# One set of small operations for two norms, channels normalised ahead of rows on ScalarE, and the next image turned ahead of the rows on TensorE

## The chip, the cores and the metric

One core of one Trainium2 chip runs the whole kernel, in float32. The metric is the device time of one execution in microseconds (us). PE is TensorE (PEld its weight loads), DVE is VectorE, ACT is ScalarE, POOL is GpSimd, SP is SyncE, which issues most of the DMAs.

## What is computed

The input `x` holds 16 images of 128 channels and 28 x 28 points (784 tokens each). A convolution block is added to it, then a routed feed-forward block is added to the tokens:

```
x = x + conv_block(ln_c(x))          # ln_c: each point normalised over its 128 channels
        # conv_block: 3x3 per channel, scale and shift, relu, channels whose largest value is
        # under 4.0 set to zero; then 1x1 (128 -> 128), scale and shift, relu, same with 0.001
t = to_tokens(x)                     # 12544 rows of 128
t = t + ffn(ln_t(t))                 # ln_t: each row normalised over its 128 values
        # ffn: logits = ln_t(t) @ Wr (8 experts); softmax over all rows; each expert takes its
        # 1024 best rows, gelu MLP 128 -> 512 -> 128, weighted, added back to its rows
x = from_tokens(t)
```

## The kernel before

The first stage, some 210 us, takes the images one after the other through a pipeline of steps. In step n, image n is at its first station, image n-1 at the next, and so on to image n-5. `steps` runs three pairs of steps written out, a loop over four pairs (steps 6 to 13), and four pairs written out to drain. The second stage (a search for each expert's threshold, then the experts, then the sum) is not touched by the change.

Each engine has its own list of instructions, executed in the order of the code; semaphores tie the lists together. `image(pair, u, lag)` gives the image that stands `lag` steps behind. The stations, by the lines of the kernel before:

- PE turns image n into 7 tiles of 112 tokens x 128 channels (`turn_x`, L671, into psA). DVE takes their statistics (`stats`, L933), and seven operations on 112 x 7 numbers make a scale and a shift of them: `moments_a` (L939 to L941), `moments_b` (L945), `moments_c` (L951), a square root on ACT (L502), `inverse` (L956), `shift` (L961). ACT then normalises the 7 tiles (L515, semaphore `s_n1`): below, the **channel norm**.
- PE turns them back into psB (L737, `s_t2`: the **back turn**) and ACT copies them into the padded image in two parts (L538, `s_pad`: the **pads**). PE makes four of the nine taps of the convolution for image n-1 as matmuls, in two halves (L658); DVE adds the other five (L969: `first_tap` on each half, then four `later_tap` on image n-2).
- ACT applies the relu (L487, `first_activation`, image n-2) and a pass that adds up signs to find dead channels (L477, `first_signs`). DVE makes a mask of the weights for image n-3 (L1037, L1045). PE multiplies (L699), ACT applies the second relu (L460) and signs (L468) (`second_activation`, image n-3), DVE masks and adds the residual (L1103, L1109).
- Rows: PE turns image n-4 into rows in psD (L716) and multiplies it with the router's weights (L720): the **row turn** and the **logits**. DVE takes statistics and moments (again L933 to L951), ACT the square root (L528). One step later, image n-5: `inverse`, logits scaled (L1062, L1065), `shift` on DVE, and ACT normalises the rows out of psD (L451, `norm_rows`, `s_n3`): the **row norm**.

There is one psA for turned images, one psB for the back turn and the 1x1 product, one psD for rows. So the row turn of image n-4 has to wait for the row norm of image n-5, which empties psD:

```
before_it = img - 1 if isinstance(img, int) and img > B - 3 else img
pe.wait_ge(s_n3, before_it)
pe.wait_ge(s_rl, before_it)
```

In each step the order on ACT is: row norm, square root of the channel norm, second activation, channel norm, first activation, square root of the rows, pads, first signs. On PE: `turn_x` of image n, first half of the convolution, 1x1 product, row turn and logits, second half of the convolution, back turn of image n. SP loads `x_in` one image ahead, and after it `x_res`, zeros for the sum in DRAM, the finished rows and x1.

Of the kernel before, what the change touches and what calls it, by code (L numbers as in the profile page):

```python
# [5 lines left out]
ALU = mybir.AluOpType  # L6
# [11 lines left out]
P = 112  # L18
# [59 lines left out]
def build(nc, x, dw_w, dw_b, bn1_g, bn1_b, bn1_m, bn1_v, pw_w, pw_b, bn2_g, bn2_b, bn2_m, bn2_v,  # L78
# [6 lines left out]
    with ExitStack() as ctx:  # L85
# [143 lines left out]
        def logit_region(img):  # L229
# [9 lines left out]
        s_t1, s_m1, s_mom1, s_std1, s_sc1, s_n1 = (sem(n) for n in (  # L239
            "ln_tokens", "ln_math", "ln_moments", "ln_std", "ln_scale", "ln_normed"))  # L240
# [5 lines left out]
        s_t3, s_m3, s_mom3, s_std3, s_sc3, s_n3, s_lg, s_rl = (sem(n) for n in (  # L246
            "row_tokens", "row_math", "row_moments", "row_std", "row_scale", "row_normed", "logits_ready", "row_logits"))
# [15 lines left out]
        s_inv1, s_inv3, s_tapn, s_sdi, s_pd, s_odd, s_sgn = (sem(n) for n in (  # L263
            "ln_inverse", "row_inverse", "inner_taps", "search_inner", "slot_count", "odd_dist_ready", "signs_summed"))
# [13 lines left out]
        def _(sp):  # L278
# [6 lines left out]
            sp.dma_start(taps_w[:, :], dw_w.rearrange("c a h w -> c (a h w)")).then_inc(s_prm, 16)  # L285

            def step(pair, u):
                on, img, q, use = image(pair, u, -1)
                if on:
                    if since(img, 2):  # L290
                        sp.wait_ge(s_t1, img * 2 - 2)
                    load_x(img, q)
# [139 lines left out]
        def _(act):  # L432
# [6 lines left out]

            def step(pair, u):  # L440
                on2, img2, q2, _ = image(pair, u, 2)
# [4 lines left out]
                def norm_rows():  # L446
                    act.wait_ge(s_sc3, img5 + 1)
# [48 lines left out]
                if on5:  # L496
                    norm_rows()
                if on:
                    if isinstance(img, int) and img == 0:
                        act.wait_ge(s_cz, 1)  # L500
                    act.wait_ge(s_mom1, img + 1)
                    nc.scalar.activation(ln_sm[:, 4, :], ln_sm[:, 3, :], ACT.Sqrt, bias=eps_c[0:P, :],  # L502
                                         scale=1.0 / C).then_inc(s_std1, 1)
                    if isinstance(img, int) and img == 0:
                        act.wait_ge(s_bnv, 1)
                        nc.scalar.activation(fold[:, 2:4], fold[:, 0:2], ACT.Sqrt).then_inc(s_bns, 1)
# [18 lines left out]
                on4, img4, _, _ = image(pair, u, 4)  # L525
                if on4:
                    act.wait_ge(s_mom3, img4 + 1)
                    nc.scalar.activation(row_sm[:, 4, :], row_sm[:, 3, :], ACT.Sqrt, bias=eps_t[0:P, :],  # L528
                                         scale=1.0 / C).then_inc(s_std3, 1)
                if on:  # L530
# [5 lines left out]
                    for a, (lo, n) in enumerate(((0, 16), (16, 12))):  # L536
                        act.wait_ge(s_t2, img * 2 + a + 1)
                        nc.scalar.activation(x_pad_v[:, q, 1 + lo:1 + lo + n, 1:1 + W],  # L538
                                             psB[:, a, 0:n * W].rearrange("c (h w) -> c h w", w=W), ACT.Copy).then_inc(s_pad, 1)
                if on2 and not ending:  # L540
# [100 lines left out]
        def _(pe):  # L641
# [31 lines left out]

            def step(pair, u):
                on, img, q, use = image(pair, u, 0)
                if on:
                    if isinstance(img, int) and img < 4:
                        if img == 0:
                            turn_x(0, 0, 0)
                            turn_weights()  # L680
                        if img < 3:
                            turn_x(img + 1, 1 - q, use + q)
                    else:
                        turn_x(img, q, use)
# [7 lines left out]
                if on3:  # L692
# [233 lines left out]
        def _(dve):  # L926


            def stats(region, st, s_math, img, s_turned):
                for a, tiles in enumerate(BANK_TILES):  # L930
                    dve.wait_ge(s_turned, img * 2 + a + 1)
                    for t in tiles:
                        ins = nc.vector.bn_stats(st[:, t, :], region[:, t, :])  # L933
                ins.then_inc(s_math, 1)

            def moments_a(st, sm, s_math, img):

                dve.wait_ge(s_math, img * 3 + 1)
                nc.vector.tensor_tensor(sm[:, 1, :], st[:, :, 1], st[:, :, 4], ALU.subtract)  # L939
                nc.vector.tensor_tensor(sm[:, 2, :], st[:, :, 2], st[:, :, 5], ALU.add)  # L940
                nc.vector.tensor_tensor(sm[:, 0, :], st[:, :, 1], st[:, :, 4], ALU.add).then_inc(s_math, 1)  # L941

            def moments_b(sm, s_math, img):
# [399 lines left out]
```

## Time and profile before

| what | value |
|---|---|
| median of 3 runs | 509.47 us (508.71 to 511.41) |
| the profiled execution's own time | 506.8 us |
| its span, first to last instruction | 505.0 us |
| busy share of the span | DVE 63%, PE 71%, ACT 54%, POOL 32% |
| first stage, image pipeline | 0 to some 212 us |
| mean granted TensorE clock | 0.841 |

Busy time says how much of a stretch an engine was executing; the idle time before an instruction, with what ended it, says for whom it waited. Starts on one engine can lie closer than durations, as instructions overlap in its pipeline: what one instruction takes of an engine's time is the distance from its start to the next one's start. The profiled execution lies 2.7 us under the median of the runs.

### The profile page before, as it was taken

How to read it: one execution, taken by the hardware profiler on the slowest of the kernel's cores; microseconds unless marked ns; L12 is line 12 of the kernel's file. 1: busy time of each engine (PE TensorE's matmuls, PEld its weight loads, DVE VectorE, ACT ScalarE, POOL GpSimd, SP SyncE). 2: the span in 40 equal slices, each digit the busy share in tenths (PEclk: the TensorE clock that was granted, in tenths of full speed). 3: DMA queues.
4: the chain of work that ended last, by engine and by line, in shares of the span. 5: the costliest groups of instructions: out<-in, count | busy, mean ns of one | idle time of the engine just before them, and what ended most of it. 6: DMA issues, size and time to landing. Idle time of an engine off the chain costs nothing.

```text
span 505.0 us, 6149 instructions
## 1 busy us (share of the span) xinstructions
PE 359.3 (71%) x1516; PEld 216.7 (43%) x1516; DVE 315.8 (63%) x1065; ACT 274.4 (54%) x588; POOL 162.8 (32%) x151
## 2 busy tenths in 40 slices
PE   4979989999999985520132789999990797560675
PEld 3645656656666653510011344454440343220564
DVE  5668999999999987688888556745720022020354
ACT  3367888889889977776630618456551242400000
POOL 4000000000000000000007777787888888867000
PEclk9989999999999998655555899999996799795555
DMA  4504655554455443440001232353444344334998
GB/s 107 187 0 133 197 187 186 178 185 161 161 178 178 129 159 95 139 118 1 0 0 44 55 95 55 96 75 55 73 86 42 37 84 37 43 26 36 275 398 346
DMA packets 33064, 58.59 MB, mean 116 GB/s; under 512 B 5864, under 2 KB 17296, under 8 KB 33040
## 3 DMA queue, kind: packets, MB, share of 16 engines
q1 hardware_dynamic: 20016, 43.15, 26.7%
q0 software_dynamic: 10368, 8.66, 12.3%
q10 hardware_dynamic: 2656, 6.51, 3.4%
q8 instruction: 9, 0.15, 0.1%
q14 instruction: 15, 0.12, 0.1%
HBM read 28.02 MB, written 23.86 MB: 103 GB/s over the span
## 4 chain that ended last, share of the span: by engine, by line
DVE 25%; issue 21%; POOL 19%; PE 15%; ACT 11%; DMA 6%; SPq 1%; DVEq 1%; POOLq 0%; ACTq 0%
POOL moe_sum L403 15%; DVE conv L969 5%; DVE row_st L933 4%; DMA x_pad<-moe_sum 4%; PE psB L827 2%; PE psC L837 2%; PE psC L658 2%; ACT signs L477 2%; ACT x_in L551 2%; DVE x L1109 2%; ACT signs L551 1%; POOL x_res L385 1%; ACT ln_tok L515 1%; DVE ln_st L933 1%; DMA moe_sum<-y_rows,slot_idx 1%
## 5 line engine op out<-in xcount | busy, mean ns | idle before, releaser
L385 POOL DMA_INDIRECT picked<-token_rows,slot_idx x32 | 31.1, 972 | 269.5 <-issue 269.5
L658 PE MATMUL psC<-x_pad,tap_diag 128*128 128x392 f32 x256 | 93.4, 510 | 9.7 <-ACT x_pad L538 9.6
L403 POOL DMA_INDIRECT moe_sum<-y_rows,slot_idx x56 | 87.8, 1568 | 19.2 <-issue 16.5
L969 DVE SCALAR_TENSOR_TENSOR conv<-x_pad,taps_w,conv 128x784 f32<-128x784 f32 x64 | 66.1, 1032 | 0.1
L658 PEld LDWEIGHTS psC<-x_pad,tap_diag 128*128 128x128 f32 x256 | 47.0, 192 | 41.6 <-ACT x_pad L538 8.9
L1255 DVE TENSOR_SCALAR y_T<-psC,b_T 128x256 f32<-128x256 f32 x30 | 13.1, 480 | 77.8 <-PE psC L837 77.8
L837 PE MATMUL psC<-hid,w 128*128 128x512 f32 x120 | 55.1, 611 | 0.6 <-ACT hid L599 0.4
L599 ACT ACTIVATE hid<-psB,b_T 128x512 f32<-128x512 f32 x32 | 21.8, 686 | 36.7 <-PE psB L827 36.6
L579 ACT ACTIVATE picked_T<-psA 128x512 f32<-128x512 f32 x16 | 9.0, 594 | 58.7 <-PE psA L806 58.7
L451 ACT ACTIVATE rows<-psD,row_sm 112x128 f32<-112x128 f32 x98 | 35.7, 464 | 6.6 <-DVE row_sm L961 6.6
L827 PE MATMUL psB<-picked_T,w 128*128 128x512 f32 x64 | 34.0, 658 | 5.1 <-ACT picked_T L579 4.0
L515 ACT ACTIVATE ln_tok<-psA,ln_sm 112x128 f32<-112x128 f32 x98 | 35.4, 458 | 2.0 <-DVE ln_sm L961 2.0
L837 PEld LDWEIGHTS psC<-hid,w 128*128 128x128 f32 x120 | 22.8, 197 | 27.4 <-issue 26.8
L699 PE MATMUL psB<-act,pw_masked 128*128 128x392 f32 x64 | 26.6, 540 | 8.4 <-DVE pw_masked L1045 8.2
L827 PE MATMUL psC<-picked_T,w 128*128 128x512 f32 x64 | 32.0, 612 | 0.0
L599 ACT ACTIVATE hid<-psC,b_T 128x512 f32<-128x512 f32 x32 | 21.7, 686 | 13.0 <-PE psC L827 13.0
L765 PE MATMUL psA<-sign_sum,half_same 128*128 128x4 f16 x16 | 3.0, 187 | 34.5 <-ACT x_in L551 33.4
L933 DVE BATCH_NORM_STATS2 ln_st<-psA 112x6 f32<-112x128 f32 x98 | 20.9, 284 | 8.2 <-PE psA L671 8.0
L1148 DVE TENSOR_SCALAR_CACHE_REDUCE conv<-dist,cand 128x784 bf16<-128x784 f32 (+1 forms) x31 | 24.6, 830 | 1.1 <-DVE cand L1166 0.7
L460 ACT ACTIVATE act<-psB,fold 128x392 f32<-128x392 f32 x32 | 20.2, 681 | 3.9 <-PE psB L699 3.9
L969 DVE SCALAR_TENSOR_TENSOR conv<-x_pad,taps_w,psC 128x392 f32<-128x392 f32 x32 | 19.7, 617 | 4.2 <-PE psC L658 4.2
L551 ACT ACTIVATE signs<-odd_dist,cand 128x784 bf16<-128x784 f32 x16 | 15.2, 948 | 12.8 <-DVE cand L1166 10.8
(218 smaller groups left out, 686.2 us busy)
## 6 DMA issues: line engine op xcount, KB each, us to landing
token_rows<-rows SPq DMA_DIRECT2D x16, 416.5 KB, 3.0
x_in<-in_x_dram SPq DMA_DIRECT2D x16, 392.0 KB, 3.5
x_res<-in_x_dram SPq DMA_DIRECT2D x16, 392.0 KB, 4.5
moe_sum<-zero_rows SPq DMA_DIRECT2D x16, 392.0 KB, 4.9
x_all<-x SPq DMA_DIRECT2D x16, 392.0 KB, 2.9
out_dram<-act ACTq DMA_DIRECT2D x16, 392.0 KB, 6.1
w<-in_L_ffn_W_dram SPq DMA_DIRECT2D x16, 256.0 KB, 3.5
ln_tok<-moe_sum SPq DMA_DIRECT2D x8, 392.0 KB, 5.6
```

The source lines that it names most:

```text
L385: nc.gpsimd.indirect_dma_start(out=picked_in[k][:, b, :], out_offset=None, in_=rows_dram, in_offset=bass.IndirectOffsetOnAxis(ap=slot_idx[ ...
L403: nc.gpsimd.indirect_dma_start(out=y_dram, out_offset=at, in_=y_rows[:, q, b, :], in_offset=None, compute_op=ALU.add).then_inc(s_sca[q], 16)
L451: ins = nc.scalar.activation(rows[:, q5, t * ROW:t * ROW + C], row_region(img5)[:, t, :], ACT.Identity, bias=row_sm[:, 6, t:t + 1], scale= ...
L515: ins = nc.scalar.activation(ln_tok[:, q, t * C:(t + 1) * C], ln_region(img)[:, t, :], ACT.Identity, bias=ln_sm[:, 6, t:t + 1], scale=ln_s ...
L551: ins = nc.scalar.activation(signs[:, lo:HW] if column == 3 else signs2[:, :], odd_dist[:, lo:HW].bitcast(F32), ACT.Sign, bias=cand[:, val ...
L599: nc.scalar.activation(hid[:, f, h * HS:(h + 1) * HS], hidden_bank[f], ACT.Gelu, bias=b1_T[:, ds(e * FT + f, 1)]).then_inc(s_gelu, 1)
L658: ins = nc.tensor.matmul(psC[:, h, 0:HALF].rearrange("c (h w) -> c h w", w=W), tap_diag[:, n, :], x_pad_v[:, q, y0:y0 + LINES, dx:dx + W], ...
L699: nc.tensor.matmul(psB[:, h, 0:HALF], pw_masked[:, q, :], act1[:, q, h * HALF:(h + 1) * HALF], start=True, stop=True).then_inc(s_pw, 1)
L827: nc.tensor.matmul(hidden_bank[f], w1[:, q, f * 128:(f + 1) * 128], picked_T[:, h * HS:(h + 1) * HS], start=True, stop=True).then_inc(s_l1, 1)
L837: ins = nc.tensor.matmul((psA if first else psC)[:, h, :], w2[:, q, f * C:(f + 1) * C], hid[:, f, h * HS:(h + 1) * HS], start=(f == 0), st ...
L933: ins = nc.vector.bn_stats(st[:, t, :], region[:, t, :])
L969: return nc.vector.scalar_tensor_tensor(o, x_pad_v[:, q, y0 + dy:y0 + dy + lines, dx:dx + W], taps_w[:, PE_TAPS + n:PE_TAPS + n + 1], acc, ...
```

## The change

It touches the first stage alone. The two norms get one statistics tile `st` and one tile of small numbers `sm` (14 columns: 7 for the channel norm, 7 for the rows), and the seven small operations run once a step on 14 columns, for the channel norm of image n+1 and the rows of image n-4. For that, `turn_x`, the statistics and the square root of an image are made one step earlier, and `x_in` is loaded one image further ahead. On PE `turn_x` moves from the head of the step to between the 1x1 product and the row turn. On ACT the channel norm stands first in a step, the row norm behind it, and both square roots stand together ahead of the pads.

```diff
-        ln_st = sb("ln_st", [P, TPI, 6])
-        ln_sm = sb("ln_sm", [P, 7, TPI])
-        row_st = sb("row_st", [P, TPI, 6])
-        row_sm = sb("row_sm", [P, 7, TPI])
+        st = sb("st", [P, 2 * TPI, 6])
+        sm = sb("sm", [P, 7, 2 * TPI])
+        ln_sm, row_sm = sm[:, :, 0:TPI], sm[:, :, TPI:2 * TPI]
...
# SP
-                on, img, q, use = image(pair, u, -1)
+                on, img, q, use = image(pair, u, -2)
...
# ACT, one step
-                if on5:
-                    norm_rows()
-                if on:
-                    act.wait_ge(s_mom1, img + 1)
-                    nc.scalar.activation(ln_sm[:, 4, :], ln_sm[:, 3, :], ACT.Sqrt, ...
-                if on3 and not ending:
+                if on5 and not on:
+                    norm_rows()
+                if on3 and not on and not ending:
                     second_activation()
                 if on:
-                    act.wait_ge(s_sc1, img + 1)
+                    act.wait_ge(s_sc, img + 1)
...
+                if on5 and on:
+                    norm_rows()
+                if on3 and on:
+                    second_activation()
                 if on2 and not ending:
                     first_activation()
...
+                def roots():
+                    if onN:
+                        act.wait_ge(s_mom, imgN + 1)
+                        ln_root(imgN)
+                    if on4:
+                        act.wait_ge(s_mom, img4 + 6)
+                        nc.scalar.activation(row_sm[:, 4, :], row_sm[:, 3, :], ACT.Sqrt, ...
                 if on4:
-                    act.wait_ge(s_mom3, img4 + 1)
-                    nc.scalar.activation(row_sm[:, 4, :], row_sm[:, 3, :], ACT.Sqrt, ...
+                    roots()
...
# PE, one step: turn_x at its head only while the pipeline fills
+                onN, imgN, qN, useN = image(pair, u, -1)
+                filling = isinstance(imgN, int) and imgN < 4
+                if filling:
+                    turn_x(imgN, qN, useN)
...
+                if onN and not filling:
+                    turn_x(imgN, qN, useN)
...
# DVE, one step
+                if on0 or on5:
+                    inverse(now_ln, now_row, now)
+                if on0 and on5:
+                    shift(img0, now)
                 if on5:
...
+                if onN:
+                    stats(ln_region(imgN), 0, s_m1, imgN, s_t1)
+                if on2:
                     later_tap(img2, q2, 4)
+                if onN:
+                    if on4:
+                        stats(row_region(img4), TPI, s_m3, img4, s_t3)
+                    moments_a(new_ln, new_row, new)
...
                 if on1:
                     first_tap(img1, q1, 0)
+                    if onN:
+                        moments_b(img0 + 1, new)
                 if on3:
+                    keep_second()
+                if onN and on1:
+                    moments_c(img0 + 1, new)
+                if on3:
+                    residual_sum()
```

The order that comes of it, in the last step written out ahead of the loop (step 5). On ACT, from the step's first instruction to its last, before:

```order
L451 ACTIVATE rows<-psD,row_sm 112x128 x7
L502 ACTIVATE ln_sm<-ln_sm,eps_c 112x7
L460 ACTIVATE act<-psB,fold 128x392 x2
L468 ACTIVATE signs,keep<-act,limits 128x784
L515 ACTIVATE ln_tok<-psA,ln_sm 112x128 x7
L487 ACTIVATE act<-conv,fold 128x784
L528 ACTIVATE row_sm<-row_sm,eps_t 112x7
L538 ACTIVATE x_pad<-psB 128x16x28
L538 ACTIVATE x_pad<-psB 128x12x28
L477 ACTIVATE signs,keep<-act,limits 128x784
```

and with the change (L516 is the channel norm, L461 the row norm, L551 the pads, L487 the first signs):

```order
L516 ACTIVATE ln_tok<-psA,sm 112x128 x7
L461 ACTIVATE rows<-psD,sm 112x128 x7
L470 ACTIVATE act<-psB,fold 128x392 x2
L478 ACTIVATE signs,keep<-act,limits 128x784
L497 ACTIVATE act<-conv,fold 128x784
L440 ACTIVATE sm<-sm,eps_c 112x7
L538 ACTIVATE sm<-sm,eps_t 112x7
L551 ACTIVATE x_pad<-psB 128x16x28
L551 ACTIVATE x_pad<-psB 128x12x28
L487 ACTIVATE signs,keep<-act,limits 128x784
```

The row norm has moved from the head of the step to behind the channel norm. On PE in the same step, before:

```order
L671 MATMUL psA<-ident,x_in 112x128 x7
L658 MATMUL psC<-x_pad,tap_diag 128x392 x4
L699 MATMUL psB<-act,pw_masked 128x392 x2
L716 MATMUL psD<-ident,x 112x128 x7
L720 MATMUL psD<-wr_c,x 112x8 x7
L658 MATMUL psC<-x_pad,tap_diag 128x392 x4
L737 MATMUL psB<-ident,ln_tok 128x112 x7
```

and with the change (L686 is `turn_x`, L730 the row turn, L751 the back turn):

```order
L673 MATMUL psC<-x_pad,tap_diag 128x392 x4
L711 MATMUL psB<-act,pw_masked 128x392 x2
L686 MATMUL psA<-ident,x_in 112x128 x7
L730 MATMUL psD<-ident,x 112x128 x7
L734 MATMUL psD<-wr_c,x 112x8 x7
L673 MATMUL psC<-x_pad,tap_diag 128x392 x4
L751 MATMUL psB<-ident,ln_tok 128x112 x7
```

`turn_x`, now of image n+1, has moved behind the 1x1 product; row turn, logits, second half of the convolution and back turn keep their order. On DVE, the later part of that step with the change:

```order
L947 BN_STATS st<-psA 112x6 x7
L992 SCALAR_TENSOR_TENSOR conv<-x_pad,taps_w,conv 128x784
L947 BN_STATS st<-psD 112x6 x7
L959 TENSOR_TENSOR sm<-st 112x14
L960 TENSOR_TENSOR sm<-st 112x14
L961 TENSOR_TENSOR sm<-st 112x14
L992 SCALAR_TENSOR_TENSOR conv<-x_pad,taps_w,psC 128x392
L965 SCALAR_TENSOR_TENSOR sm<-sm 112x14
L1078 TENSOR_SCALAR keep<-keep 128x1
L971 TENSOR_TENSOR sm<-sm 112x14
L1086 SCALAR_TENSOR_TENSOR x<-act,keep,x_res 128x784
L992 SCALAR_TENSOR_TENSOR conv<-x_pad,taps_w,psC 128x392
```

Statistics of both norms now stand ahead of one set of moments on 14 columns, where there were two sets on 7.

## Rows read from the trace of the kernel before

**Rows 1.** Stretches: us; busy us (count) of PE, PEld, DVE, ACT, POOL; clock; DMA; GB/s.

```profile
52.00:168.00 116.00, 107.17 (x551) 72.18 (x550) 110.28 (x403) 103.14 (x252) 0.00 (x0) 1.00 0.54 176
```

**Rows 2.** Who waited for whom, 52 to 168 us: us in total, times, longest.

```profile
ACT row_sm L528 <- DVE row_sm L951: 7.3, 11, 0.7
```

**Rows 3.** Timeline of DVE, one loop step: start, duration, engine, line, operation.

```profile
101.28 0.16 DVE L939 TENSOR_TENSOR ln_sm<-ln_st 112x7 f32<-112x7 f32 x1
...
101.52 0.28 DVE L1045 TENSOR_SCALAR pw_masked<-pw_T,keep 128x128 f32<-128x128 f32 x1
...
102.74 0.16 DVE L951 TENSOR_TENSOR ln_sm<-ln_sm 112x7 f32<-112x7 f32 x1
102.86 1.03 DVE L969 SCALAR_TENSOR_TENSOR conv<-x_pad,taps_w,conv 128x784 f32<-128x784 f32 x1
...
103.93 1.03 DVE L969 SCALAR_TENSOR_TENSOR conv<-x_pad,taps_w,conv 128x784 f32<-128x784 f32 x1
...
106.95 1.48 DVE L933 BATCH_NORM_STATS2 row_st<-psD 112x6 f32<-112x128 f32 x7
```

**Rows 4.** Timeline of ACT, the same step.

```profile
100.53 2.55 ACT L451 ACTIVATE rows<-psD,row_sm 112x128 f32<-112x128 f32 x7 [0.40 <-DVE row_sm L961]
...
103.14 1.27 ACT L460 ACTIVATE act<-psB,fold 128x392 f32<-128x392 f32 x2
104.52 0.95 ACT L468 ACTIVATE signs<-act,limits 128x784 bf16<-128x784 f32 x1
...
105.47 2.53 ACT L515 ACTIVATE ln_tok<-psA,ln_sm 112x128 f32<-112x128 f32 x7
107.86 1.06 ACT L487 ACTIVATE act<-conv,fold 128x784 f32<-128x784 f32 x1
109.64 0.30 ACT L528 ACTIVATE row_sm<-row_sm,eps_t 112x7 f32<-112x7 f32 x1 [0.72 <-DVE row_sm L951]
109.85 0.86 ACT L538 ACTIVATE x_pad<-psB 128x448 f32<-128x448 f32 x2
110.60 0.94 ACT L477 ACTIVATE signs<-act,limits 128x784 bf16<-128x784 f32 x1
```

**Rows 5.** Timeline of PE, the same step and the head of the next.

```profile
101.85 1.58 PE L699 MATMUL psB<-act,pw_masked 128*128 128x392 f32 x4
103.27 0.93 PE L716 MATMUL psD<-ident,x 128*112 128x128 f32 x7
...
105.34 2.88 PE L658 MATMUL psC<-x_pad,tap_diag 128*128 128x392 f32 x8
108.06 0.84 PE L737 MATMUL psB<-ident,ln_tok 112*128 112x112 f32 x7
...
110.51 2.90 PE L658 MATMUL psC<-x_pad,tap_diag 128*128 128x392 f32 x8 [0.84 <-ACT x_pad L538]
```

**Rows 6.** Timeline while the pipeline fills, all engines, images 1 to 4.

```profile
19.07 0.84 PE L737 MATMUL psB<-ident,ln_tok 112*128 112x112 f32 x7
...
19.65 0.89 ACT L538 ACTIVATE x_pad<-psB 128x448 f32<-128x448 f32 x2 [2.63 <-PE psB L737]
...
23.72 0.30 ACT L502 ACTIVATE ln_sm<-ln_sm,eps_c 112x7 f32<-112x7 f32 x1 [3.18 <-DVE ln_sm L951]
...
29.21 0.91 ACT L538 ACTIVATE x_pad<-psB 128x448 f32<-128x448 f32 x2
29.83 4.59 PE L658 MATMUL psC<-x_pad,tap_diag 128*128 128x392 f32 x8 [0.86 <-ACT x_pad L538]
...
40.82 0.91 ACT L538 ACTIVATE x_pad<-psB 128x448 f32<-128x448 f32 x2
...
52.02 0.87 ACT L538 ACTIVATE x_pad<-psB 128x448 f32<-128x448 f32 x2
```

**Rows 7.** Timeline, the pads of the last two images (14 and 15).

```profile
167.71 0.86 ACT L538 ACTIVATE x_pad<-psB 128x448 f32<-128x448 f32 x2
...
178.97 0.86 ACT L538 ACTIVATE x_pad<-psB 128x448 f32<-128x448 f32 x2
```

More of the change, by code:

```diff
@@ L438, in _, with ln_root @@
             nc.scalar.activation(warm[:, :], eps_c[:, :], ACT.Sqrt)
+            def ln_root(img):
+                nc.scalar.activation(ln_sm[:, 4, :], ln_sm[:, 3, :], ACT.Sqrt, bias=eps_c[0:P, :],
+                                     scale=1.0 / C).then_inc(s_std1, 1)
+            act.wait_ge(s_mom, 1)
+            ln_root(0)
+            act.wait_ge(s_bnv, 1)
+            nc.scalar.activation(fold[:, 2:4], fold[:, 0:2], ACT.Sqrt).then_inc(s_bns, 1)
             def step(pair, u):
+                onN, imgN, _, _ = image(pair, u, -1)
                 on2, img2, q2, _ = image(pair, u, 2)
@@ L539, in step @@
                                              psB[:, a, 0:n * W].rearrange("c (h w) -> c h w", w=W), ACT.Copy).then_inc(s_pad, 1)
+                if onN and not on4:
+                    roots()
                 if on2 and not ending:
@@ L672, in turn_x @@
                     ins.then_inc(s_t1, 1)
+            turn_x(0, 0, 0)
+            turn_weights()
             def step(pair, u):
[L675 to L684, printed above, removed]
+                onN, imgN, qN, useN = image(pair, u, -1)
+                filling = isinstance(imgN, int) and imgN < 4
+                if filling:
+                    turn_x(imgN, qN, useN)
                 on1, img1, q1, use1 = image(pair, u, 1)
@@ new lines, in moments_b, with moments_c, inverse @@
+            def moments_b(number, cols):
+                dve.wait_ge(s_ma, number + 1)
+                nc.vector.scalar_tensor_tensor(sm[:, 1, cols], sm[:, 1, cols], C / 4.0, sm[:, 1, cols], ALU.mult, ALU.mult)\
+                    .then_inc(s_mb, 1)
+            def moments_c(number, cols):
+                dve.wait_ge(s_mb, number + 1)
+                nc.vector.tensor_tensor(sm[:, 3, cols], sm[:, 1, cols], sm[:, 2, cols], ALU.add).then_inc(s_mom, 1)
+            def inverse(ln, row, cols):
+                if ln is not None:
+                    dve.wait_ge(s_std1, ln + 1)
+                if row is not None:
+                    dve.wait_ge(s_std3, row + 1)
+                nc.vector.reciprocal(sm[:, 5, cols], sm[:, 4, cols]).then_inc(s_inv, 1)
@@ L1066, in step @@
                                             logit_region(img5), inv, ALU.mult).then_inc(s_rl, 1)
+                    dve.wait_ge(s_rl, img5 + 1)
+                if not (on0 and on5) and (on0 or on5):
+                    shift(img0, now)
+                if on0 and isinstance(img0, int) and img0 == 0:
+                    setup_rest()
+                if on2 and (on1 or not on3):
+                    later_tap(img2, q2, 1)
                 if on3 and on1:
                     keep_first()
-                if on5:
-                    dve.wait_ge(s_rl, img5 + 1)
-                    shift(row_sm, s_inv3, s_sc3, img5)
@@ L1114, in step @@
+                if on4 and not onN:
+                    stats(row_region(img4), TPI, s_m3, img4, s_t3)
+                    moments_a(None, img4, new)
                 if on1:
                     first_tap(img1, q1, 1)
-                if on4:
-                    moments_b(row_sm, s_m3, img4)
-                    moments_c(row_sm, s_m3, s_mom3, img4)
+                if on4 and not onN:
+                    moments_b(img0 + 1, new)
+                    moments_c(img0 + 1, new)
+            stats(ln_region(0), 0, s_m1, 0, s_t1)
@@ L1120, in _ @@
+            moments_a(0, None, columns(True, False))
+            moments_b(0, columns(True, False))
+            moments_c(0, columns(True, False))
+            setup_first()
             steps(dve, step)
```

123 lines of the change are left out of this document (48 added, 75 removed).

## The prediction

> **What bounds the kernel now.** I read the busy times by stretch first, then the waits, then the timelines of DVE, ACT and PE over one step. In the steady part of the first stage (52 to 168 us, ten steps) DVE is busy 110.28 of 116 us, 95%, ACT 103.14 us, 89%, and the granted TensorE clock is full [rows 1]. The longest waits of ACT end on DVE: before the rows' square root it stands still in 11 steps for 7.3 us [rows 2]. So DVE sets the pace. A step, measured from the pads of image 4 to those of image 14, is (167.71 - 52.02) / 10 = 11.57 us [rows 6, 7]. ACT and PE are not far behind, and this matters: what DVE saves counts until another engine, or a ring of waits through several, needs as long.
>
> **What the change takes from DVE.** One set of seven small operations a step. A set costs what lies between its operations' starts and the next ones: the three moments 101.52 - 101.28 = 0.24 us; one whose result the next tap waits beside (L951) 102.86 - 102.74 = 0.12 us, and L956 stands likewise; L945 and L961 0.08 each, a third of the three [rows 3]. Sum 0.64 us. Fourteen columns for seven: seven more numbers in a row cost next to nothing against 0.16 us for one such operation (taken as nothing; were the length to cost in proportion, it would be 0.64 us and the saving zero, the other bound). DVE then needs 10.9 us a step.
>
> **What it makes of ACT and PE.** Here lies the forecast. The row turn waits for the row norm, because psD is single; that edge is the same in both kernels. Before, the row norm stood first on ACT, and when it ended (100.53 + 2.55 = 103.08) the row turn followed at 103.27 [rows 4, 5]. Now the channel norm stands ahead of it. Followed from one channel norm to the next, each link a wait or the order of one engine:
>
> - channel norm, seven tiles, to the row norm's start: 107.86 - 105.47 = 2.39 us [rows 4]
> - row norm to its last tile's end: 2.55 us [rows 4]
> - hand-over to PE's row turn: 103.27 - 103.08 = 0.19 us [rows 4, 5]
> - row turn and logits, to the second half of the convolution: 105.34 - 103.27 = 2.07 us [rows 5]
> - that half, to the back turn: 108.06 - 105.34 = 2.72 us [rows 5]
> - the back turn's first bank, until the pads can start: 19.65 - 19.07 = 0.58 us, from a place where ACT waited for just that [rows 6]
> - pads, to the first signs: 110.60 - 109.85 = 0.75 us [rows 4]
> - signs, to the next channel norm: 0.95 us, as from the second signs to the channel norm now, 105.47 - 104.52 [rows 4]
>
> Sum 12.20 us. It is a ring: no step of the steady part can be shorter, whatever DVE saves. Before, the same ring had no channel norm between the signs and the row norm, and so 2.39 us of room. `turn_x` was moved ahead of the row turn on PE, where PE waits anyway: from the pads, 110.51 - 109.85 = 0.66 us to the first half of the convolution, 2.72 for it, 103.27 - 101.85 = 1.42 for the product and 0.93 for `turn_x`, as for the row turn's seven tiles, end 5.7 us after the pads [rows 4, 5], while the row norm ends 0.75 + 0.95 + 2.39 + 2.55 = 6.6 us after them. So this part costs nothing, and if the row norm came earlier it would be next.
>
> DVE's chain fits inside. The root needs the moments of both norms, which come after `keep_second`; from the second signs to the row root lie 109.64 - 104.52 = 5.12 us now, with a residual sum and a half tap between that the change places behind. The second signs start 2.39 + 2.39 + 1.38 (103.14 to 104.52 [rows 4]) = 6.2 us into the ring, and the pads 10.5 us into it. DVE reaches the moments near 9.1, the roots end near 9.6. ACT then waits about 0.9 us for the back turn, and DVE has about 1 us to spare in a step. SP's `x_in` loads, a step further ahead, and its other DMAs keep their order, and none of their data is used earlier than a step after its issue.
>
> **The sum.** It is made at the pads of each image.
>
> 1. Filling. Up to the pads of image 1 (19.65 [rows 6]) nothing moves. Image 2's root stood at 23.72 behind two taps; now its statistics lie in DVE's wait for the convolution, the root follows the pads at 20.4 and DVE's scale is done at 21.2. But the pads of image 2 still queue behind the first relu, which needs all taps: three at 1.07, statistics 1.4, a tap 1.03, so 26.6; relu 1.06; pads near 27.7 (29.21 before). Image 3: signs to 29.6, its channel norm at once; convolution half, masked product, `turn_x` of image 4 to 33.2, statistics 1.4, tap 1.03, relu 1.06: pads near 36.7 (40.82 before). Image 4: channel norm 38.8 to 41.3, `turn_x`, statistics from 42.2, tap 0.95, rows' statistics 1.5, moments, half a tap and two small ones 1.2 to 47.3, roots 0.4: pads at 47.7 against 52.02 [rows 3, 4, 6]. Gain **-4.3 us**. If the clock falls here as it did at 29.83, where eight convolution matmuls took 4.59 us and not 2.88 [rows 5, 6], it is -2.6.
> 2. Ten steps, pads 4 to pads 14: 10 x 12.20 = 122.0 against 115.7: **+6.3 us**.
> 3. The last one, pads 14 to 15, took 178.97 - 167.71 = 11.26 us [rows 7]. With the change it is 12.20, and more: no next image is left, so the rows' moments come behind the residual sum as before, and the row root stands 5.12 us after the second signs started, 6.16 + 5.12 + 0.21 = 11.5 us into the ring, 1.0 later than the back turn allows. 13.2 - 11.26 = **+1.9 us**.
> 4. Draining and the second stage: same instructions, the same distances from the root; 0, with 0.5 to either side, as `keep_first` now stands behind a tap.
>
> -4.3 + 6.3 + 1.9 = +3.9 us. On the profiled execution's 506.8 us that is 510.7; the median lies 2.7 above that execution, so 509.47 + 3.9 = **513.4 us**, 0.8% slower. The ring may be read wrong by 0.15 us at its hand-overs, 1.6 us over eleven rounds, and the filling by 1.7: the forecast's own range is 510 to 517.
>
> One view speaks against this. The Trainium skill (Perfetto Trace Analysis, Identifying the Most-Contended Engine) takes the engine with the highest occupancy as the one to improve first. DVE has it here, and by that rule alone relieving DVE would bring the whole saving, the first rival below. The rows agree that DVE is the fullest; they also show two others within reach, and a ring that occupancy doesn't show.
>
> **Rivals.**
>
> *DVE keeps setting the pace and its saving comes through.* Eleven steps shorter by 0.64 us, 7.0, and the filling's 4.3: about 498 us. For it: DVE at 95%, and ACT's waits for it [rows 1, 2]. Against it: the ring's sum would have to be 1.3 us too large, and it consists of rows. Where the order on ACT didn't bind after all, this is what is left. Chance 0.18.
>
> *The two cancel.* The ring binds, but at 11.85 us: the convolution half and the turns were timed with PE's queue full, and if PE, standing before the row turn, has its weights loaded and the later links closer together, some 0.35 us a round are lost from my sum. Then 10 x 0.28 + 1.6 - 4.3 = 0: 509.5 us. For it: the hand-overs are the softest terms. Against it: PE's matmuls stand at even distances, waiting or not. Chance 0.20.
>
> *The clock falls.* PE now stands still some 1.2 us before every row turn, beside its wait for the pads. At half clock the PE part of the ring, 5.4 us, takes 4.59 / 2.88 = 1.6 times that [rows 5, 6], 3.2 us more; three such steps and it is 523 us. Against it: the clock was full through ten steps with waits of 0.84 us in them [rows 1, 5]. The Trainium skill (TensorE: Matmul & The Clock Gate, on the clock gate) says that the throttled state is the default and activity releases it; the fill's row at 29.83 agrees. Chance 0.07.
>
> **Numbers.** The forecast has 0.55. A measurement of this kernel can tell about 0.5% from no change. Slower by more (over 512.0): most of the forecast's range, 0.41, the clock's 0.07 and a little of the cancelling case, 0.50. Within 0.5%: the rest of the forecast, 0.14, and most of the cancelling case, 0.30. Faster: the first rival and a little of the second, 0.20. The range leaves out the first rival and the clock's far end: 505 to 518 us.
>
> **What would show it.** Right: channel norms 12.2 us apart in the steady part; ACT waiting before the pads for PE's back turn and no longer for DVE before the row root; PE waiting before the row turn for the row norm; DVE idle about 1 us a step, with half as many small operations; pads of image 4 near 47.7 and of image 14 near 169.7. Wrong: DVE still without idle time and steps near 10.9 us (first rival), steps near 11.85 (second), a granted clock under 1.00 between 48 and 170 us (third), or a median under 507.

## The result, and the profile after

The changed kernel takes 522.1 us (median of 10 runs, 518.1 to 525.7), the kernel before 508.6 in runs on the same chip: ratio 1.0255, 95% interval 1.0219 to 1.0292. The prediction was 513.4 us in a range of 505 to 518. The direction was right; the time lies 4.1 us above the range.

The profiled execution of the changed kernel took 519.8 us, with a span of 518.0 us. First the stretches (columns as in [rows 1]): the ten-step stretch of [rows 1], and 6.3 us out of it.

```profile
52.00:168.00 116.00, 101.97 (x489) 68.97 (x488) 94.95 (x295) 90.34 (x219) 0.00 (x0) 0.93 0.48 156
...
69.20:75.50 6.30, 6.30 (x16) 3.66 (x16) 3.56 (x13) 1.15 (x3) 0.00 (x0) 0.51 0.28 83
```

DVE fell from 95% to 82% busy, ACT from 89% to 78%: no engine is full. The granted clock, 1.00 before, is 0.93, and in the second stretch 0.51: TensorE runs there at 1.2 instead of 2.4 GHz, although it is busy all the time. Below, such a stretch at half clock is called a fall of the clock.

The waits from 52 to 180 us (total us, times, longest):

```profile
ACT x_pad L551 <- PE psB L751: 13.8, 10, 3.6
ACT sm L440 <- DVE sm L971: 12.2, 10, 1.6
PE psD L730 <- ACT rows L461: 11.4, 10, 1.2
```

The third row is the new wait: in every step PE stands still 1.1 to 1.2 us before the row turn, until the row norm is through. The first row is the wait at the ring's other end, ACT for the back turn. Its longest is 3.6 us, and that is a step with half the clock. ACT's wait for DVE (second row) has not gone, it has moved from the rows' root [rows 2] to the channels' root, which now stands first; behind it ACT waits once more, for PE (0.60 and 0.61 us in the rows that follow), so it does not set the step.

The ACT timeline of one undisturbed step:

```profile
99.97 0.89 ACT L551 ACTIVATE x_pad<-psB 128x448 f32<-128x448 f32 x2 [0.60 <-PE psB L751]
...
101.68 2.55 ACT L516 ACTIVATE ln_tok<-psA,sm 112x128 f32<-112x128 f32 x7
104.07 2.60 ACT L461 ACTIVATE rows<-psD,sm 112x128 f32<-112x128 f32 x7
...
112.14 0.89 ACT L551 ACTIVATE x_pad<-psB 128x448 f32<-128x448 f32 x2 [0.61 <-PE psB L751]
112.91 0.95 ACT L487 ACTIVATE signs<-act,limits 128x784 bf16<-128x784 f32 x1
...
113.84 2.55 ACT L516 ACTIVATE ln_tok<-psA,sm 112x128 f32<-112x128 f32 x7
```

And PE's, of a step in which the clock fell and of the undisturbed one above, each from the row turn to the back turn:

```profile
66.78 0.97 PE L730 MATMUL psD<-ident,x 128*112 128x128 f32 x7 [1.16 <-ACT rows L461]
67.59 1.80 PE L734 MATMUL psD<-wr_c,x 128*112 128x8 f32 x14
69.25 5.57 PE L673 MATMUL psC<-x_pad,tap_diag 128*128 128x392 f32 x8
74.62 1.20 PE L751 MATMUL psB<-ident,ln_tok 112*128 112x112 f32 x7
...
106.72 0.98 PE L730 MATMUL psD<-ident,x 128*112 128x128 f32 x7 [1.10 <-ACT rows L461]
107.53 1.45 PE L734 MATMUL psD<-wr_c,x 128*112 128x8 f32 x14
108.84 2.88 PE L673 MATMUL psC<-x_pad,tap_diag 128*128 128x392 f32 x8
111.56 0.84 PE L751 MATMUL psB<-ident,ln_tok 112*128 112x112 f32 x7
```

The undisturbed step closes the ring that the prediction followed, from one channel norm to the next: 2.39 + 2.60 + 0.05 (to PE's row turn) + 2.12 + 2.72 + 0.58 + 0.77 + 0.93 = 12.16 us. In the other, the wait is nearly the same (1.16 us) and the instructions are the same, but the convolution half takes 5.57 us instead of 2.88 (its four matmuls stand as x8 in the rows), and what follows is 3.4 us late.

The pads of images 4, 14 and 15 [rows 6, 7]:

```profile
47.71 0.89 ACT L551 ACTIVATE x_pad<-psB 128x448 f32<-128x448 f32 x2
...
178.26 0.89 ACT L551 ACTIVATE x_pad<-psB 128x448 f32<-128x448 f32 x2 [0.68 <-PE psB L751]
...
191.10 0.30 ACT L538 ACTIVATE sm<-sm,eps_t 112x7 f32<-112x7 f32 x1 [2.93 <-DVE sm L971]
191.31 0.86 ACT L551 ACTIVATE x_pad<-psB 128x448 f32<-128x448 f32 x2
```

PE in that last step:

```profile
185.00 0.98 PE L730 MATMUL psD<-ident,x 128*112 128x128 f32 x7 [1.93 <-ACT rows L461]
...
187.12 2.88 PE L673 MATMUL psC<-x_pad,tap_diag 128*128 128x392 f32 x8
```

The filling gained what was forecast. The ten steps took 130.55 us: six of 12.17 to 12.25, and four of 15.60, 13.86, 13.92 and 13.85, each with one of the convolution's second halves at 4.2 to 5.6 us. The last step took 13.05, and the clock stayed full in it although PE's pause there is the longest, 1.93 us. Image 15 is 12.3 us later than before (178.97), the end 13.0.

### The profile page after: what moved, and what is told of

Same layout as the page of the kernel before. It is cut to its first block, busy times and chain, and to the rows that moved or that the text cites. A ratio compares the mean times of both kernels' runs of the same rounds, so it can differ in the third digit from the quotient of the medians.

```text
span 518.0 us, 6043 instructions
## 1 busy us (share of the span) xinstructions
PE 365.9 (71%) x1516; PEld 223.7 (43%) x1516; DVE 313.4 (61%) x988; ACT 274.2 (53%) x588; POOL 162.8 (31%) x151
## 4 chain that ended last, share of the span: by engine, by line
PE 26%; ACT 19%; POOL 18%; DVE 15%; issue 14%; DMA 7%; POOLq 0%; ACTq 0%; DVEq 0%; SPq 0%
POOL moe_sum L402 15%; PE psC L673 8%; ACT rows L461 6%; ACT ln_tok L516 5%; DMA x_pad<-moe_sum 4%; DVE st L947 3%; DVE conv L992 3%; PE psD L734 3%; PE psB L841 2%; PE psC L851 2%; PE psD L730 2%; ACT x_in L566 2%; ACT signs L566 1%; DMA moe_sum<-y_rows,slot_idx 1%; ACT signs L487 1%
## 5 line engine op out<-in xcount | busy, mean ns | idle before, releaser
L673 PE MATMUL psC<-x_pad,tap_diag 128*128 128x392 f32 x256 | 99.0, 534 | 7.9 <-ACT x_pad L551 6.3
L673 PEld LDWEIGHTS psC<-x_pad,tap_diag 128*128 128x128 f32 x256 | 49.6, 203 | 41.6 <-issue 6.8
L461 ACT ACTIVATE rows<-psD,sm 112x128 f32<-112x128 f32 x98 | 36.2, 512 | 0.8 <-DVE sm L984 0.8
L516 ACT ACTIVATE ln_tok<-psA,sm 112x128 f32<-112x128 f32 x98 | 35.7, 475 | 0.8 <-DVE sm L984 0.8
L947 DVE BATCH_NORM_STATS2 st<-psA 112x6 f32<-112x128 f32 x105 | 22.3, 284 | 12.7 <-PE psA L686 12.6
L614 ACT ACTIVATE hid<-psC,b_T 128x512 f32<-128x512 f32 x32 | 21.6, 686 | 14.0 <-PE psC L841 14.0
L711 PE MATMUL psB<-act,pw_masked 128*128 128x392 f32 x64 | 25.3, 520 | 4.7 <-DVE pw_masked L1068 4.7
L947 DVE BATCH_NORM_STATS2 st<-psD 112x6 f32<-112x128 f32 x112 | 24.7, 287 | 5.8 <-PE psD L734 5.8
L551 ACT ACTIVATE x_pad<-psB 128x448 f32<-128x448 f32 (+1 forms) x32 | 14.2, 495 | 18.1 <-PE psB L751 18.1
```

What stands on the lines that cost most here:

```text
L461: ins = nc.scalar.activation(rows[:, q5, t * ROW:t * ROW + C], row_region(img5)[:, t, :], ACT.Identity, bias=row_sm[:, 6, t:t + 1], scale= ...
L516: ins = nc.scalar.activation(ln_tok[:, q, t * C:(t + 1) * C], ln_region(img)[:, t, :], ACT.Identity, bias=ln_sm[:, 6, t:t + 1], scale=ln_s ...
L614: nc.scalar.activation(hid[:, f, h * HS:(h + 1) * HS], hidden_bank[f], ACT.Gelu, bias=b1_T[:, ds(e * FT + f, 1)]).then_inc(s_gelu, 1)
L673: ins = nc.tensor.matmul(psC[:, h, 0:HALF].rearrange("c (h w) -> c h w", w=W), tap_diag[:, n, :], x_pad_v[:, q, y0:y0 + LINES, dx:dx + W], ...
L947: ins = nc.vector.bn_stats(st[:, lo + t, :], region[:, t, :])
```

## The experiments

The theory after the result: a ring of 12.2 us through ACT and PE (a closed chain of waits from one step to the next) paces the loop, as forecast, and the pause that it leaves PE before each row turn lets the granted clock fall in some steps. The rivals: something else makes those steps long; one of the two orders alone is to blame; the shared small operations are worth nothing. Eight kernels tested this; two repeats of the changed kernel and one more kernel looked into the clock's falls. Line numbers in rows are those of each kernel.

**Both orders put back, the shared operations kept.** Row norm first on ACT, the row turn first on PE; on DVE the statistics in the order in which PE delivers.

```
# ACT
-                if on5 and not on:
+                if on5:
                     norm_rows()
...
-                if on5 and on:
-                    norm_rows()
# PE: from ahead of the row turn to behind its logits
                 if onN and not filling:
                     turn_x(imgN, qN, useN)
# DVE: behind later_tap(img2, q2, 4) and the rows' statistics
                     stats(ln_region(imgN), 0, s_m1, imgN, s_t1)
```

> The changed kernel with its one set of small operations kept, but the old order on two engines: on ACT the row norm stands ahead of the channel norm again, on PE the row turn and the logits ahead of the turn of the next image, and DVE takes the rows' statistics ahead of the next image's. Theory (ring plus clock): the ring loses the channel norm, 12.2 - 2.39, and gains the wait of the turned image for it; from one row norm to the next 4.92 (both norms) + 0.19 + 0.8 (turn of the next image) + 2.72 + 0.58 + 0.75 + 0.95 = 10.9 us. DVE needs about as long, so steps of 10.9 to 11.2 us against 11.57 in the kernel before; PE hardly waits, so the clock stays full between 48 and 170 us. Time 499 to 504 us, faster than both. Rival (the shared set of operations costs, its longer chain from statistics to scale binds): steps stay near 12.2 or above and the time at 513 or more.

Measured: 500.3 us, ratio 0.982 (0.979 to 0.985). The stretch from 49 to 159 us:

```profile
49.00:159.00 110.00, 105.32 (x552) 72.00 (x550) 105.73 (x331) 103.83 (x251) 0.00 (x0) 1.00 0.54 182
```

DVE is at 96% again, the clock full, and ten steps take 158.75 - 48.97 = 109.8 us, 10.98 each. Time and steps are as expected: without the two orders the change gains 8.6 us (508.9 to 500.3), and the two orders turn the gain into a loss. How much of the gain is the shared set's is measured below.

**Each order put back alone.** ACT's alone (the first part of the diff above):

> The changed kernel with only ACT's order put back: row norm ahead of channel norm. The turn of the next image still stands ahead of the row turn on PE and waits for the channel norm to empty psA. Theory (the ring): both norms stay in the ring, 4.92, and the turn of the next image joins it, 0.8: 4.92 + 0.19 + 0.8 + 2.07 + 2.72 + 0.58 + 0.75 + 0.95 = 13.0 us a step at full clock, and PE stands still 2.0 us a step, so the clock falls in more steps: 530 to 545 us. Rival (ACT's order alone is the cause): steps near 11.2 us and a time under 506 us.

Measured: 518.0 us, ratio 1.016 (1.011 to 1.021). Two rows of PE's timeline:

```profile
104.56 0.65 PE L684 MATMUL psA<-ident,x_in 128*112 128x128 f32 x4 [0.82 <-ACT ln_tok L516]
105.61 0.54 PE L684 MATMUL psA<-ident,x_in 128*112 128x128 f32 x3 [0.40 <-ACT ln_tok L516]
105.99 0.93 PE L728 MATMUL psD<-ident,x 128*112 128x128 f32 x7
```

Still a ring, of 12.51 us: the row turn stands behind the next image's turn, and that waits, bank by bank, for the channel norm to read psA. The time was under the range expected, for two reasons: the steps were half a microsecond shorter, since the first bank is turned while ACT still reads the second, and the clock stayed full (1.00), which was not expected either. PE stands still there too, but in two pieces.

PE's and DVE's order alone (the other two parts of the diff):

> The changed kernel with only PE's order put back: row turn and logits ahead of the turn of the next image, DVE's statistics in the same order; channels are still normalised ahead of rows on ACT. Theory (the ring): two norms, row turn and logits, then the turn of the next image, all in it: 4.94 + 0.19 + 2.07 + 0.8 + 2.72 + 0.58 + 0.75 + 0.95 = 13.0 us a step at full clock, 2 us of it PE standing still, falls of the clock in more steps: 530 to 545 us. Rival (moving the turn on PE is what costs): steps near 11.2 us, time under 506 us.

Measured: 544.2 us, ratio 1.068 (1.062 to 1.073). From 47 to 203 us, and the row turn of one step with its convolution half:

```profile
47.00:203.00 156.00, 132.70 (x553) 91.35 (x551) 110.09 (x332) 102.99 (x252) 0.00 (x0) 0.82 0.39 129
```

```profile
101.03 0.97 PE L728 MATMUL psD<-ident,x 128*112 128x128 f32 x7 [1.93 <-ACT rows L461]
...
105.40 4.66 PE L673 MATMUL psC<-x_pad,tap_diag 128*128 128x392 f32 x8
```

PE has one pause of 1.9 us instead of 1.1, and the clock falls in every step; steps are 14.6 or 16.3 us, in turn from the third on. Neither order alone is to blame, and neither can be put back alone: with either left, the row turn comes behind the channel norm.

**PE kept busy in its pause.** The changed kernel with five products that nothing reads, between the next image's turn and the row turn.

```
                 if onN and not filling:
                     turn_x(imgN, qN, useN)
+                if onN and image(pair, u, 4)[0]:
+                    for _ in range(5):
+                        nc.tensor.matmul(psC[:, 0, HALF:HALF + 120], ident[:, :], pw_T[:, 0:120], start=True, stop=True)
```

> The changed kernel, and between the turn of the next image and the row turn PE makes five matmuls of 120 columns into columns of psC that nothing reads, about 1.0 us of work in the 1.2 us in which it stands still there. Theory (it is PE's standing still there that lets the clock fall): no fall between 48 and 170 us, every step 12.2 us, time shorter than the changed kernel by the 8.5 us that its four falls cost: 511 to 514 us, and the runs lie closer together than the 518 to 526 us of the changed kernel. Rival (the clock falls for another reason, or the falls aren't what costs beyond the ring): falls stay, time 518 to 526 us; if the filler were in the way, steps over 12.3 us.

Measured: 516.8 us, ratio 1.013 (1.010 to 1.016), above what was expected. The ten steps are all 12.17 to 12.26 us, as the theory has it. But image 4's pads come at 50.74. Of these 3.0 us, 1.9 are there at image 1's pads already: the clock was full later, the first sixteen convolution matmuls took 6.69 us and not 5.43, and a profile of the unedited kernel below shows the same. The other 1.1 come in step 4, where PE has no pause and the products stand in its way. And the last step, where none were put, fell:

```profile
179.66 0.98 PE L733 MATMUL psD<-ident,x 128*112 128x128 f32 x7 [1.93 <-ACT rows L461]
...
182.17 5.58 PE L673 MATMUL psC<-x_pad,tap_diag 128*128 128x392 f32 x8
```

So the products moved to steps 5 to 15, into the other bank:

```
+                if image(pair, u, 0)[0] and image(pair, u, 5)[0]:
+                    pe.wait_ge(s_taken, img1 * 2)
+                    for _ in range(5):
+                        nc.tensor.matmul(psC[:, 1, HALF:HALF + 120], ident[:, :], pw_T[:, 0:120], start=True, stop=True)
```

> As the run with PE kept busy, but the five unread matmuls stand in steps 5 to 15 alone: not in step 4, where the row turn waits for no row norm and they were in the way (pads of image 3 to those of image 4 took 11.98 us there, 10.87 in the changed kernel), and also in step 15, where the clock fell. Theory (ring plus clock): pads of image 4 near 47.7 us, ten steps of 12.2, last one 13.2, no fall before the draining, pads of image 15 near 183; time 512 to 514 us, which is the sum as predicted (513.4) with the clock full. Rival (something else than the falls lengthens the last step or the filling): 516 us or more as in the first run of this kind.

Measured: 512.2 us, ratio 1.0063 (1.0036 to 1.0090). The stretch from 48 to 170 us, PE before one row turn, and the pads of images 4, 14 and 15:

```profile
48.00:170.00 122.00, 117.42 (x650) 84.66 (x650) 106.99 (x332) 102.80 (x251) 0.00 (x0) 1.00 0.50 164
```

```profile
102.19 1.27 PE L718 MATMUL psC<-pw_T,ident 128*128 128x120 f32 x10
103.45 0.98 PE L734 MATMUL psD<-ident,x 128*112 128x128 f32 x7
```

```profile
47.80 0.89 ACT L551 ACTIVATE x_pad<-psB 128x448 f32<-128x448 f32 x2
...
169.95 0.89 ACT L551 ACTIVATE x_pad<-psB 128x448 f32<-128x448 f32 x2 [0.68 <-PE psB L755]
...
183.00 0.86 ACT L551 ACTIVATE x_pad<-psB 128x448 f32<-128x448 f32 x2
```

(The five products stand as x10.) With more work on PE the kernel is 9.9 us faster than the changed one (522.1 - 512.2), and the last step, with products ahead of a wait of 0.82 us, took 13.05 us without a fall. The row turn comes no earlier, only PE's standing still before it is gone or shorter. This settles the long steps: they were the clock. What is left, 3.3 us over the kernel before (512.2 - 508.9), is the change as it would be with the clock full.

**How far one execution follows from its falls.** The changed kernel profiled twice more, unedited.

> The changed kernel once more, nothing edited, to see how far one execution's time follows from its falls of the clock. Theory (the falls are the whole of the spread): its time is 511.4 us, that of the profiled execution with the extra products and no fall, plus the sum of what its ten steps from the pads of image 4 to those of image 14 are longer than 12.2 us each, within 1 us; steps without a fall are 12.17 to 12.25 us. Another number of falls than four is likely, as ten executions lay between 518 and 526 us. Rival (something else moves too): the time differs from that sum by over 2 us.

> The same kernel a third time, with the same expectation: time equal to 511.4 us plus the excess of its ten steps over 12.2 us, within 1 us; rival: over 2 us off.

Measured: 522.0 and 527.3 us. The first had six long steps, 134.07 us for ten, which by that reckoning gives 523.5: 1.5 off, between the two expectations. The second had five, 133.92 us, reckoned 523.3 and 4.0 off: the rival, as it was put. Its profile has the reason. The pads of images 4, 14 and 15, and PE in the filling and in the last step:

```profile
49.47 0.89 ACT L551 ACTIVATE x_pad<-psB 128x448 f32<-128x448 f32 x2
...
183.39 0.89 ACT L551 ACTIVATE x_pad<-psB 128x448 f32<-128x448 f32 x2 [0.68 <-PE psB L751]
...
199.66 0.86 ACT L551 ACTIVATE x_pad<-psB 128x448 f32<-128x448 f32 x2
```

```profile
14.86 6.65 PE L673 MATMUL psC<-x_pad,tap_diag 128*128 128x392 f32 x16
...
190.14 0.98 PE L730 MATMUL psD<-ident,x 128*112 128x128 f32 x7 [1.93 <-ACT rows L461]
...
193.04 5.45 PE L673 MATMUL psC<-x_pad,tap_diag 128*128 128x392 f32 x8
```

Against the execution without a fall: 1.67 us in the filling, where the first sixteen convolution matmuls took 6.65 us and not 5.43; 11.77 in the ten steps; 3.22 in the last step, which fell as well. Sum 16.7 us at image 15's pads, of 15.9 in the span. In the first repeat 12.15 of 10.6, in the first profile 8.31 of 8.4; what follows the pads varies by up to 1.6 us. So these three executions differ by the time spent at half clock, to within that 1.6 us, but over the whole first stage, not over ten steps alone.

**A shorter pause.** The last diff with `range(2)`.

> The changed kernel with two unread products in place of five between the turn of the next image and the row turn, so that TensorE stands still about 0.6 us there and not 1.2. Theory (it is the length of this one wait that lets the clock fall; waits of 0.82 and 0.40 us left it alone): no fall between the pads of image 4 and those of image 15, 12.2 us a step, 511 to 514 us. Rival (any wait at this place, with the one for the pads, is enough now and then): one to four falls, 514 to 522 us.

Measured: 516.4 us (512.0 to 518.4 in four runs), ratio 1.011 (1.006 to 1.016). The rival:

```profile
92.71 0.97 PE L734 MATMUL psD<-ident,x 128*112 128x128 f32 x7 [0.72 <-ACT rows L461]
...
94.83 4.57 PE L673 MATMUL psC<-x_pad,tap_diag 128*128 128x392 f32 x8
```

In the ten steps PE waits only 0.65 to 0.73 us, and the clock fell in three of them (13.93, 13.87, 13.93 us), where waits of 0.82 and 0.40 us, above, left it full. In the last step it waits 1.49 us, and the clock stayed full. So the length of this one wait alone does not decide it, as far as one profile of each kernel tells.

**The row norm's place alone, in the kernel before.** The seven tiles behind the channel norm, all else as it was.

```
-                if on5:
+                if on5 and not on:
                     norm_rows()
...
+                if on5 and on:
+                    norm_rows()
                 if on2 and not ending:
                     first_activation()
```

> The kernel before with one edit: on ACT the row norm stands behind the channel norm. Small operations, PE, DVE and SP are those of before. Theory (the ring): now the second activation stands in the ring too, as it precedes the channel norm on ACT and waits for the product: from pads to pads 0.66 + 2.72 + 2.1 (product to second relu's end) + 0.95 + 2.39 + 2.55 + 0.19 + 2.07 + 2.72 + 0.58 = 16.9 us a step at full clock against 11.57; PE stands still over 6 us in each, so the clock falls every step: 17 to 22 us a step, 570 to 620 us. Rival (the merged operations are what made the change slow, ACT's order is hidden): within 1% of the kernel before.

Measured: 629.2 us, ratio 1.23 (1.226 to 1.243), above the range expected: steps of 21.6 to 23.3 us.

```profile
155.84 1.74 PE L718 MATMUL psD<-ident,x 128*112 128x128 f32 x7 [7.01 <-ACT rows L451]
157.37 2.65 PE L722 MATMUL psD<-wr_c,x 128*112 128x8 f32 x14
159.87 4.38 PE L660 MATMUL psC<-x_pad,tap_diag 128*128 128x392 f32 x8
```

The row turn waits 7 us, the clock falls every step (0.73 from 53 to 278 us). So the edge from the row norm to the row turn had no such room as the move asks for. In the change the early turn and the early statistics come with it, and putting those two back behind the logits and the rows' statistics cost 22 us, above.

**The worth of the shared set.** The kernel with both orders back, each small operation written as two of 7 columns.

```
+                for c in parts(cols):
+                    nc.vector.tensor_tensor(sm[:, 1, c], st[:, c, 1], st[:, c, 4], ALU.subtract)
...
```

> The version with both orders put back (500 us), but each of the seven small operations issued as two of 7 columns, as before the change: seven more instructions a step on DVE. Theory: DVE has no idle time in that version, so a step grows by some 7 x 0.09 = 0.6 us, from 11.0 to 11.6, and the time by 6 to 7 us: 506 to 508 us; the shared set is then worth all that this version gains in the steady part. Rival (there the ring over ACT and PE, 10.9 us, is the bound as much as DVE): under 3 us, 500 to 503.

Measured: 505.3 us, ratio 0.991 (0.988 to 0.995), 5.0 us over the kernel with both orders back: between the two expectations. The three moments in DVE's timeline, first with both orders back and then here:

```profile
102.04 0.18 DVE L957 TENSOR_TENSOR sm<-st 112x14 f32<-112x14 f32 x1
...
102.33 0.61 DVE L990 SCALAR_TENSOR_TENSOR conv<-x_pad,taps_w,psC 128x392 f32<-128x392 f32 x1
```

```profile
103.49 0.17 DVE L961 TENSOR_TENSOR sm<-st 112x7 f32<-112x7 f32 x1
...
103.98 0.61 DVE L1001 SCALAR_TENSOR_TENSOR conv<-x_pad,taps_w,psC 128x392 f32<-128x392 f32 x1
```

0.29 us for three of 14 columns, 0.49 for six of 7. The shared set is not the whole gain: even without it this version is 3.6 us under the kernel before (508.9). Its image 4's pads come at 48.61 us, 3.4 earlier than there, with an image's turn and statistics made a step ahead and no fall of the clock in the filling.

**The last root behind the pads.** Both orders back, and in step 15 the rows' root, which no image's pads need, after the pads.

```
-                if on4:
+                if on4 and (onN or not on):
                     roots()
...
-                if onN and not on4:
+                if (onN and not on4) or (on4 and on and not onN):
                     roots()
```

> The version with both orders put back (500 us), and in step 15 the rows' square root behind the pads. There ACT stood still 2.92 us before that root, with the pads of the last image queued behind it, and PE 3.36 us for the pads. Theory: the last step shortens from 13.06 to some 10.2 to 11 us, the time by 2 to 3 us: 497 to 498.5 us. Rival (the wait moves to the next step, where the rows' inverse and the draining chain follow the same root): within 1 us of 500.3.

Measured: 498.4 us, ratio 0.978 (0.974 to 0.982), within the range expected, the fastest version here and faster than both kernels.

```profile
168.90 0.89 ACT L549 ACTIVATE x_pad<-psB 128x448 f32<-128x448 f32 x2 [0.15 <-PE psB L749]
...
171.68 0.30 ACT L536 ACTIVATE sm<-sm,eps_t 112x7 f32<-112x7 f32 x1 [1.89 <-DVE sm L969]
```

With both orders back alone, the last pads came at 171.81 and the root at 171.60. So the pads come 2.9 us earlier, the root no earlier, and the end gains 1.8. That the drain waits in part for DVE's chain to that root is argued from its wait of 1.89 us.

## Why the prediction was off

**The filling** held: image 4's pads at 47.7 us, as reckoned, with the clock full there. That it fits to the tenth is partly luck, as the two repeats had 48.01 and 49.47 us.

**The ring** held: 12.17 to 12.25 us a step against 12.20. Single links were off by up to 0.14 us (the hand-over to the row turn 0.05, not 0.19), and others made up for it. ACT waits for the back turn 0.6 us where 0.9 was reckoned, PE before the row turn 1.1 to 1.2 where 1.2 was. The 2.39 us of room given to the old ring are too many: without the channel norm its links add up to 9.81 us, 1.76 under the 11.57 of a step. The sum does not use that figure.

**DVE** held: it is busy 10.7 us of a step (106.99 over ten steps with the clock full) where 10.9 was reckoned. The shared set is worth less than taken: writing each operation as two made the ten steps 113.84 us and not 109.78, 0.41 us a step where 0.64 was taken. Fourteen columns cost 0.01 to 0.02 us more than seven an operation, which had been taken as nothing, and what remains of the difference was not traced.

**The last step** held: 13.05 us against 13.2. **Draining and the second stage**, put at 0 with 0.5 to either side, took from image 15's pads to the end 0.7 us more than before in the first profile, 1.0 and 0.2 less in the repeats.

**The sum with a full clock** held: +3.9 us was reckoned, and the kernel with PE kept busy is 3.3 us over the kernel before. At its pads the terms are -4.2, +6.5 and +1.8 us, where -4.3, +6.3 and +1.9 stood.

**The step that failed** is the argument by which the third rival, the clock, got a chance of 0.07 and the sum none of its cost: "the clock was full through ten steps with waits of 0.84 us in them". Those ten steps had one pause each, and four of them a second of up to 0.4 us, on a PE that was otherwise busy (107.17 of 116 us). The ring adds one of 1.1 us to every step and stretches the step, and this was let pass as if the earlier steps bore on it. A row that the prediction used for the price alone spoke for the rival: the 4.59 us at 29.83 [rows 6] came behind three short pauses of the kernel before, two of them here and 0.86 us in that row:

```profile
27.51 0.57 PE L737 MATMUL psB<-ident,ln_tok 112*128 112x112 f32 x4 [1.57 <-ACT ln_tok L515]
28.47 0.51 PE L737 MATMUL psB<-ident,ln_tok 112*128 112x112 f32 x3 [0.38 <-ACT ln_tok L515]
```

There too half the clock came behind pauses of which none was longer than 1.6 us. The sum gave the clock nothing; in the runs its falls cost 9.9 us in the median, and the rival's own sign, a granted clock under 1.00 between 48 and 170 us, is in the profile (0.93). The rival had the place right. Its time, 523 us, is close partly by luck: it took three falls at 3.2 us, and the three profiles have four to six at 1.6 to 3.4. It had the wrong chance, and so the range ended at 518.

The Trainium skill (TensorE: Matmul & The Clock Gate, A second HAM failure mode: psum-queue depth-cycling) tells of a kernel in which short idle times between groups of matmuls, repeated in every iteration, were enough to make the clock go to and fro between its two levels. The traces here agree: pauses of 0.7 to 1.2 us, one a step beside the one for the pads, and up to six fallen steps in one execution. Read beside the ring, that rule weighed against the row with 0.84.

**The first rival** (DVE sets the pace, 498 us) is near what the change gives once the orders are put back: 500.3, and 498.4 with the last root moved. In the changed kernel itself it fell, as did **the second** (a ring of 11.85 us).

**Open** is why the clock falls in just these steps. It fell in four, six and six of eleven steps in three profiles of one program, in none with two waits of 0.82 and 0.40 us before the row turn, in three with one of 0.7, in every step with one of 1.9 once PE's order was put back. But the last step of the changed kernel has a wait of 1.9 too, and fell in one of the three profiles. The profile shows the fall and not what the chip decides by. That ten runs of the changed kernel spread by 7.6 us where ten of the kernel before spread by 3.8 is laid to this, which is argued: it was seen in three profiled executions, not in the ten timed ones, and in another session nineteen runs of the kernel before spread by 5.7.

## What to carry to other kernels

When an engine at 95% is to be relieved, first follow the ring that its neighbours close once it is out of the way, link by link from the timeline: here the change without its new orders was worth 0.6 us a step (11.57 to 10.98), and the new orders set a floor 0.6 us above the old pace (12.2). Price every new pause of TensorE at both clocks; that earlier pauses left the clock full says nothing of one more. To tell a slow clock from a late wait, fill the pause with products that nothing reads: if the kernel gets faster with more work, it was the clock.

## What had not been expected of the hardware

- A pause of 1.1 to 1.2 us before one group of matmuls, in steps of 12.2 us, was followed by half the clock in four, six and five of ten steps in three executions of one program; a pause of 0.7 us in three of ten; 1.9 us in every step of one version, but in only one of three last steps of the first program. Each fall of that program made its step 1.6 to 3.4 us longer.
- With unread products of 1.27 us in that pause the clock stayed at 1.00 for all eleven steps in the one profile, and the kernel took 9.9 us less in the median.
- Two pauses of 0.82 and 0.40 us with 0.65 us of work between them left the clock at 1.00 in the one profile of them, though one of 0.7 did not.
- A small DVE operation of 14 columns took 0.18 us where one of 7 took 0.16 to 0.17.
